# Three x tiles ahead of the first weights, and new orders of work for the first three units of a fused attention and expert layer

## The edit

- GpSimd waits for x tile 2 before it asks for head 0's weights (before: ahead of head 1's). The second half of head 1's weights comes in two quarters, and SyncE asks for x tile 4 when the first of them is there (before: when head 1's first half was there).
- Unit 0 is projected by halves of the features: q, k and v over features 0 to 1023, of tiles 0 to 2 and then of tile 3, and then q, k and v over the other half, 512 tokens wide. Before, each tile was projected by itself over all features.
- Unit 1 is projected by halves of the features too; unit 2 tile by tile (128 tokens wide); unit 4 takes the order by half blocks that unit 2 had.
- For q, k and v of units 0 to 2 there are three PSUM banks, so the scores of tiles x < 8 use two banks in place of three, and the first 8 attention outputs one bank in place of two.
- From tile 4 on, ScalarE writes the second half of the normalized tile, with bias -mean times rstd that VectorE computes.
- The steps at which statistics, norms and transposes stand, and the order of SyncE's transfers, are set anew. ScalarE does one Ln at its start.

```diff
 def score_bank(x):
-    return (4, 5)[x % 2] if x >= SC0[NU - 1] else (4, 5, 2)[x % 3]
+    return (4, 5)[x % 2] if x >= SC0[NU - 1] or x < 8 else (4, 5, 2)[x % 3]
 def score_bank_before(x):
...
@@ -64,40 +64,38 @@
 def av_bank(a):
-    return 6 if a >= 4 * (NU - 1) - 1 or a % 2 == 0 else 3
+    return 6 if a >= 4 * (NU - 1) - 1 or a < 8 or a % 2 == 0 else 3
...
-LN_STEPS = {(1, 2): (4, 0), (1, 3): (4, 1), (1, 5): (5, 0), (1, 6): (5, 1),
-            (1, 9): (6, 0), (1, 10): (6, 1), (2, 1): (7, 0), (2, 2): (7, 1)}
-X_STATS = {(0, 11): 4, (1, 3): 5, (1, 6): 6, (1, 9): 7,
-           (2, 2): 8, (2, 5): 9, (2, 9): 10, (3, 0): 11, (3, 5): 12,
-           (4, 0): 13, (4, 5): 14, (5, 0): 15}
-X_NORM = {(1, 0): 4, (1, 4): 5, (1, 7): 6, (1, 11): 7,
-          (2, 3): 8, (2, 6): 9, (2, 10): 10, (3, 2): 11, (3, 7): 12,
-          (4, 2): 13, (4, 7): 14, (5, 2): 15}
-def x_tiles_of(i):
-    return [t for (p, _), t in X_NORM.items() if p == i]
+LN_STEPS = {(2, 1): (5, 0), (2, 2): (5, 1), (2, 4): (6, 0), (2, 5): (6, 1),
+            (2, 7): (7, 0), (2, 8): (7, 1)}
+X_STATS = {(1, 8): 4, (2, 0): 5, (2, 2): 6, (2, 4): 7, (2, 7): 8,
+           (3, 0): 9, (3, 3): 10, (3, 6): 11, (4, 0): 12, (4, 3): 13,
+           (5, 0): 14, (5, 3): 15}
+X_NORM = {(1, 10): 4, (2, 1): 5, (2, 3): 6, (2, 6): 7, (2, 8): 8,
+          (3, 2): 9, (3, 5): 10, (3, 8): 11, (4, 2): 12, (4, 5): 13,
+          (5, 2): 14, (5, 5): 15}
 def done_at(i, k):
-    if i == 0:
+    if i in (0, 2):
         return k - 9 if k >= 9 else None
-    if i == 2:
+    if i == 1:
+        return {7: 0, 9: 1, 11: 2}.get(k)
+    if i == 4:
         return {5: 0, 7: 1, 11: 2}.get(k)
     return k // 4 if k % 4 == 3 else None
 def qkv_bank(g):
-    return 3 if g == 2 else g % 2
+    return (0, 1, 3)[g % 3] if g < 9 else g % 2
...
@@ -384,26 +389,40 @@
                             ).then_inc(st_out[t % 2], 16)
             e.dma_start(out=cbuf[:], in_=consts_t.ap()).then_inc(ld_const, 16)
-            for t in range(8):
-                if t == 4:
-                    e.wait_ge(ld_w[0][1], 16)
+            for t in range(4):
                 load_x(t)
-            for i in range(NU + 1):
-                if i >= 1:
-                    turn_v(i - 1)
+            turn_v(0)
+            e.wait_ge(ld_w1, 16)
+            for t in range(4, 9):
+                load_x(t)
+            turn_v(1)
+            turn_att(0)
+            for t in range(9, 12):
+                load_x(t)
+            turn_tokens(8)
+            load_x(12)
+            turn_v(2)
+            turn_att(1)
+            for t in range(9, 12):
+                turn_tokens(t)
+                load_x(t + 4)
+            turn_v(3)
+            turn_att(2)
+            turn_tokens(12)
+            turn_tokens(13)
+            turn_v(4)
+            turn_att(3)
+            turn_tokens(14)
+            turn_tokens(15)
+            for i in range(6, NU + 1):
+                turn_v(i - 1)
                 if i == NU:
...
-                if i >= 2:
-                    turn_att(i - 2)
-                for t in x_tiles_of(i):
-                    if t >= PE_TILES:
-                        turn_tokens(t)
-                    if t + 4 < NT:
-                        load_x(t + 4)
+                turn_att(i - 2)
...
@@ -429,12 +448,27 @@
         def pool_program(e):
             for h in range(H):
                 p = h % 2
-                if h == 1:
+                if h == 0:
                     e.wait_ge(ld_x[2], 16)
                 if h >= 2:
                     e.wait_ge(qkv_done, 3 * (AT[(h - 2, 3)] + 1))
                 for hh in range(2):
+                    if h == 1 and hh == 1:
+                        e.dma_start(
+                            out=wbf[:, 9216:10752]
+                            .rearrange("p (x f) -> p x f", f=384),
+                            in_=wqkv[1, 1024:1536, :]
+                            .rearrange("(x p) f -> p x f", p=128)
+                        ).then_inc(ld_w1, 16)
+                        e.dma_start(
+                            out=wbf[:, 10752:12288]
+                            .rearrange("p (x f) -> p x f", f=384),
+                            in_=wqkv[1, 1536:2048, :]
+                            .rearrange("(x p) f -> p x f", p=128)
+                        ).then_inc(ld_w[1][1], 16)
+                        continue
...
@@ -518,48 +552,86 @@
                 if k % 4 == 3:
                     ins.then_inc(qkv_done)
-            def project_first(k):
-                t, m = k // 3, k % 3
+            def part(to, m, c, x, n, o=0, first=True):
+                return e.matmul(to[:, o:o + n], wbf[:, 384 * c + 128 * m:
+                                                    384 * c + 128 * m + 128],
+                                R1[:, x + 512 * c + o:x + 512 * c + o + n],
+                                start=(c == 0 and first), stop=(c == 15))
+            def project_first():
+                e.wait_ge(xt_copied, 6)
+                e.wait_ge(ld_w[0][0], 16)
+                for m in range(3):
+                    for c in range(8):
+                        part(bank(qkv_bank(m)), m, c, 0, 384)
+                token_transposes(6)
+                token_transposes(7)
+                e.wait_ge(xt_copied, 7)
+                for m in range(3):
+                    for c in range(8):
+                        part(bank(qkv_bank(m)), m, c, 0, 128, 384, False)
+                e.wait_ge(xt_copied, 8)
+                e.wait_ge(ld_w[1][0], 16)
+                for m in range(3):
+                    for c in range(8, NCH):
+                        ins = part(bank(qkv_bank(m)), m, c, 0, 512)
+                    ins.then_inc(qkv_done)
+            def project_second(k):
+                m, half = (k % 6) // 2, k // 6
+                if k in (0, 2, 4):
+                    e.wait_ge(qkv_copied, m + 1)
+                if k == 0:
+                    e.wait_ge(ld_w[0][1], 16)
+                if k == 6:
+                    e.wait_ge(ld_w1, 16)
+                    e.wait_ge(ld_w[1][1], 16)
+                to = bank(qkv_bank(3 + m))
+                for c in range(8 * half + 4 * (k % 2), 8 * half + 4 * (k % 2) + 4):
+                    w = 6144 + 384 * c + 128 * m
+                    ins = e.matmul(to, wbf[:, w:w + 128],
+                                   R1[:, 512 * c:512 * c + 512],
+                                   start=(c == 0), stop=(c == 15))
+                if k in (7, 9, 11):
+                    ins.then_inc(qkv_done)
+            def project_third(k):
+                t, m = 4 + k // 3, k % 3
+                if k < 3:
+                    e.wait_ge(qkv_copied, 4 + m)
                 if m == 0:
                     e.wait_ge(xt_copied, 2 * t + 1)
-                if k == 0:
-                    e.wait_ge(ld_w[0][0], 16)
-                o = 128 * t
-                to = bank(qkv_bank(m))[:, o:o + 128]
                 for c in range(NCH):
                     if c == 8 and m == 0:
                         e.wait_ge(xt_copied, 2 * t + 2)
-                    if c == 8 and k == 0:
-                        e.wait_ge(ld_w[1][0], 16)
-                    w = 384 * c + 128 * m
-                    ins = e.matmul(to, wbf[:, w:w + 128],
-                                   R1[:, 512 * c + o:512 * c + o + 128],
-                                   start=(c == 0), stop=(c == 15))
-                if t == 3:
+                    ins = part(bank(qkv_bank(6 + m)), m, c, 8192, 128,
+                               128 * (t - 4))
+                if t == 7:
                     ins.then_inc(qkv_done)
-            def project_third(k):
+            def project_fifth(k):
...
-                if k in (0, 1):
-                    e.wait_ge(xt_copied, 11 + k)
-                if k in (4, 5):
-                    e.wait_ge(xt_copied, 11 + k)
+                if k in (0, 4):
+                    e.wait_ge(xd_moved[0], moved(k // 2))
+                    e.wait_ge(xd_moved[1], moved(k // 2 + 1))
...
-                to = bank(qkv_bank(g))[:, o:o + n]
                 for c in cs:
-                    w = 384 * c + 128 * m
-                    x = 8192 + 512 * c + o
-                    ins = e.matmul(to, wbf[:, w:w + 128], R1[:, x:x + n],
-                                   start=(c == 0), stop=(c == 15))
+                    ins = part(bank(qkv_bank(g)), m, c, 16384, n, o)
                 if k in (5, 7, 11):
                     ins.then_inc(qkv_done)
@@ -587,7 +659,7 @@
                 e.wait_ge(v_moved[i % 2], moved(i))
                 e.wait_ge(exp_done, SC0[i] + last + 1)
                 e.wait_ge(mask_done, a + 1)
-                if a >= 4 * (NU - 1) - 1:
+                if 1 <= a <= 8 or a >= 4 * (NU - 1) - 1:
                     e.wait_ge(att_done, a)
                 elif a >= 2:
...
@@ -618,15 +690,27 @@
             e.wait_ge(ld_const, 16)
             for g in range(6):
                 token_transposes(g)
-            for i in range(NU + 1):
+            project_first()
```

(85 more changed lines are left out.)

## The computation

```python
def _layernorm(x, eps=1e-5):
    m, v = x.mean(-1, keepdims=True), x.var(-1, keepdims=True)
    return (x - m) / sqrt(v + eps)

def attention(x):                       # 16 heads of 128, causal
    q, k, v = split(x @ w_qkv)          # w_qkv 2048 x 6144
    attn = softmax(where(causal, (q / sqrt(128)) @ k.T, -1e10))
    return concat(attn @ v) @ w_out     # w_out 2048 x 2048

def experts(x):                         # dense layer + 8 LoRA experts, top 2
    p = softmax(x @ router_w.T)
    w = top 2 of p, scaled to sum 1, zero elsewhere
    return x @ weight.T + 2.0 * sum_e w[e] * (x @ lora_A[e].T) @ lora_B[e].T

x = x + _layernorm(attention(_layernorm(x)))
x = x + _layernorm(experts(_layernorm(x)))
```

## The kernel as it stood

| | before |
|---|---|
| time, median of 3 runs | 1457.09 us |
| undisturbed runs | 1453.57 and 1457.09 us |
| the profiled execution's own time | 1451.87 us |
| its span (slowest core) | 1450.3 us |
| spans of the 8 cores | 1444.8 to 1450.3 us |
| TensorE matmuls busy | 1387.2 us, 96% |
| VectorE busy | 626.8 us, 43% |
| ScalarE busy | 509.0 us, 35% |

### One profiled run, no edit

How to read it: one execution, slowest core, us unless ns; L and a number is a source line. 1 busy time by engine, 2 the same in 40 slices (tenths; PEclk the granted TensorE clock), 3 DMA queues, 4 the chain that set the end, 5 groups by cost and what they waited for, 6 DMA issues and landing times.

```text
span 1450.3 us, 25936 instructions; the slowest of 8 cores (1444.8 to 1450.3 us)
## 1 busy us (share of the span) xinstructions
PE 1387.2 (96%) x8417; PEld 725.6 (50%) x8576; DVE 626.8 (43%) x1555; ACT 509.0 (35%) x883; POOL 50.6 (3%) x65
## 2 busy tenths in 40 slices
PE   3779999999999999999999999999999999999997
PEld 3544555555555555555555554554444444444443
DVE  4785333233333333333333333324454447566664
ACT  2424533534435344335345342452121222122222
POOL 1000000000000000000000001001000000000000
PEclk9999999999999999999999999999999999999999
DMA  9994814324135044154142246869942263233332
GB/s 192 233 214 72 102 24 59 45 44 59 25 58 67 16 66 59 23 66 56 27 59 42 44 63 88 113 113 173 187 105 78 88 103 88 88 102 116 89 95 95
DMA packets 188304, 124.48 MB, mean 86 GB/s; under 512 B 123664, under 2 KB 173456, under 8 KB 186256
## 3 DMA queue, kind: packets, MB, share of 16 engines
q1 hardware_dynamic: 135488, 79.79, 24.2%
q0 software_dynamic: 52688, 43.03, 21.8%
HBM read 119.67 MB, written 16.78 MB: 94 GB/s over the span
## 4 chain that ended last, share of the span: by engine, by line
PE 91%; DMA 3%; DVE 3%; issue 2%; ACT 1%; SPq 0%; DVEq 0%; POOL 0%; ACTq 0%; POOLq 0%
PE PS L516 41%; PE PS L701 15%; PE PS L611 15%; PE PS L597 8%; PE PS L578 8%; DMA R<-wqkv 2%; DVE sst L759 1%; DMA R<-R 1%; PE PS L712 1%; PE PS L724 1%; PE PS L536 1%; DVE R L775 1%; SPq L329 0%; PE PS L494 0%; ACT R L1026 0%
## 5 line engine op out<-in xcount | busy, mean ns | idle before, releaser
L516 PE MATMUL PS<-R 128*128 128x512 bf16 x2867 | 722.8, 380 | 4.6 <-issue 0.3
L1026 ACT ACTIVATE R<-PS,cbuf 128x512 bf16<-128x512 f32 (+3 forms) x640 | 383.4, 622 | 490.7 <-PE PS L578 481.3
L516 PEld LDWEIGHTS PS<-R 128*128 128x128 bf16 x2976 | 280.0, 98 | 280.5 <-issue 2.1
L701 PE MATMUL PS<-R 128*128 128x512 bf16 x998 | 226.5, 379 | 1.1
L611 PE MATMUL PS<-R 128*128 128x512 bf16 x1002 | 221.8, 379 | 1.9 <-DVE R L799 0.7
L578 PE MATMUL PS<-R 128*128 128x384 bf16 (+2 forms) x639 | 201.8, 348 | 2.4 <-ACT R L1026 1.5
L597 PE MATMUL PS<-R 128*128 128x129 bf16 x2176 | 165.4, 220 | 12.0 <-DMA R<-R 5.4
L597 PEld LDWEIGHTS PS<-R 128*128 128x128 bf16 x2176 | 141.8, 98 | 68.6 <-issue 16.7
L611 PEld LDWEIGHTS PS<-R 128*128 128x128 bf16 x1024 | 99.8, 98 | 119.6 <-issue 1.4
L701 PEld LDWEIGHTS PS<-R 128*128 128x128 bf16 x1024 | 98.9, 98 | 115.0
L807 DVE TENSOR_TENSOR R<-R,cbuf 128x128 bf16<-128x128 bf16 x256 | 56.4, 221 | 196.3 <-ACT R L1026 193.0
(11 more groups left out here) (57 smaller groups left out, 482.7 us busy)
## 6 DMA issues: line engine op xcount, KB each, us to landing
R<-wqkv POOLq DMA_DIRECT2D x32, 768.0 KB, 14.4
R<-x SPq DMA_DIRECT2D x16, 1024.0 KB, 7.6
R<-x SPq DMA_DIRECT2D x32, 512.0 KB, 5.1
out<-R SPq DMA_DIRECT2D x15, 1024.0 KB, 3.9
R<-w_out POOLq DMA_DIRECT2D x16, 512.0 KB, 13.3
R<-weightT POOLq DMA_DIRECT2D x8, 1024.0 KB, 39.7
R<-R SPq DMA_TRANSPOSE x152, 3.4
out<-R SPq DMA_DIRECT2D x4, 256.0 KB, 2.3
```

The costliest lines, as they stand in the source:

```text
L516: ins = e.matmul(to, wbf[:, w:w + 128], R1[:, x:x + 512], start=(c == 0), stop=(c == 15))
L701: e.matmul(to, x2T[t % 2][:, 128 * c:128 * c + 128], wT[:, 2048 * c + 512 * f:2048 * c + 512 * f + 512], start=(c == 0), stop=False)
L1026: e.activation(slot(x)[:, o:512], bank(score_bank(x))[:, o:512], AF.Exp, bias=EBIAS, scale=1.0).then_inc(exp_done)
```

## Expected

Only the head could give time back, its pace set by the order of DMA's bytes and VectorE's work per tile: 6 us plus perhaps 3 us of clock, less 2 us, about 7 of 1454; predicted 1447 us, range 1437 to 1457.

## Measured

Slower: a run takes 0.63% more time than it did.

The changed kernel took 1463.21 us in the median of 6 runs, the kernel before 1453.09 us; the ratio is 1.0063, with a 95% interval of 1.0047 to 1.0078: 9 us (1453 x 0.0063) slower. The profiled execution took 1463.47 us, its span is 1461.9 us.

A forecast was written before the change was run, and what follows sets the result against it.

The forecast's parts named there:

- the 7 us of forecast gain: Head of the program: 6 us and perhaps 3 us of clock, less 2 us, about 7 us of 1454.
- Unit 0 ends near 41 us.: Unit 0 works on the first half while the second arrives; 5.2 us of matmuls left, ending near 41 against 45 us.
- Unit 1 no longer stops for token transposes and ends near 55 us, when head 1's weights are in.: Unit 1 on TensorE: no stops for token transposes, its end near 55 us set by the arrival of head 1's weights.
- Tiles 4 to 7 come later, the last near 65 us: DMA of x tiles 4 to 7: later than before, the last near 65 us, with 14 MB loaded.
- Unit 3 starts near 76 us: After the last tile near 65 us, 6.5 us of work on it and 3.6 us of matmuls; 76 in place of 82.4 us.
- The shorter wait should mostly spare the half clock: Before unit 3, four wide matmuls took 1.91 us where eight take 1.89; sparing this half clock gives perhaps 3 us.
- Less 2 us for narrow matmuls and the single output bank.: A cost on TensorE from narrow matmuls and the single output bank, 2 us taken off the gain.
- The other side: Tiles 4 to 15 behind head 1's weights and the serial output bank hold units 2 and 4 longer: about 1462 us.

## Looking back

### Why the prediction was wrong

The prediction was 1447 us, 7 us faster; the kernel became 9 us slower. **The main cause is the order of ScalarE's and VectorE's work at the end of unit 2**, the projection of tiles 4 to 7. With ScalarE's copy of tile 7 put ahead of its work for tile 8, and VectorE's attention outputs put ahead of its projection copies, and nothing else changed, the kernel took 1455.4 us in one execution, against 1463; the copy alone gave 3.3 us. In a second pair of kernels (x tiles loaded ahead of the DMA transpose of unit 0's V in both) the same two orders took the time from 1465.8 to 1457.5 us. So 7 to 8 of the 9 us lost are in two orders, in a stretch of 12 us. That is half of the 16 us between forecast and measurement; what became of the 7 us of forecast gain is argued below and not shown by a run.

- *"Unit 0 ends near 41 us."* Right in kind: with work by halves of the features it ended at 42.2 us, before at 44.1.
- *"Unit 1 no longer stops for token transposes and ends near 55 us, when head 1's weights are in."* The first half is right: TensorE worked nearly without a break to 52.5 us. The end is wrong in the reason and the time. The weights held nothing up there. TensorE stood still from 52.5 to 57.0 us for the bank of the first attention output, because VectorE had the statistics of tile 4 ahead of it and tile 4 was not there before 53.0 us. Unit 1's last matmuls ended at 59.1 us, and unit 2's projection started at 63.3 us.
- *"Tiles 4 to 7 come later, the last near 65 us", after its 14 MB.* The bytes were not the limit: DMA was busy 0.80 of the time where it had been 0.90. Tile 4 was asked for at 45.2 us because SyncE's order put the DMA transpose of V, which needs unit 0's result, ahead of it; with the tiles first it was asked for at 40.4. Then VectorE set the pace, with the statistics of tiles 5, 6 and 7 at 61.8, 66.3 and 71.3 us.
- *"Unit 3 starts near 76 us", from the last tile's 6.5 us and 3.6 us of matmuls.* This is the step that failed. It added up the work of the last tile and left out what stands ahead of that work in each engine's order. Unit 3 started at 90.6 us, 14.6 us late. Some 6 us of that were lost before VectorE began tile 7 (at 71.3 us, where the forecast has it there at 65), the other 8 us behind it. Tile 7's second half waited for tile 8's half norm on ScalarE, and each attention output needed VectorE, which first took a projection that TensorE made after that output: 3.46, 1.55 and 1.48 us of waits in the last twelve, and half clock between them. Exchanging the two orders brought the start of unit 3 to 86.0 us, and that of unit 5 from 129.6 to 120.8.
- *"The shorter wait should mostly spare the half clock", 3 us.* The opposite. Waits of 4.5, 3.5 and 4.1 us were each followed by a stretch at half clock: the granted clock was 0.86, 0.86 and 0.91 from 36 to 145 us, where one stretch at 0.91 was before. The two levels show in 16 matmuls of one shape, 1.06 us and 1.91 us. So waits cost more than their length: up to 145 us TensorE was idle 48.3 us against 43.4 before, 5 us more, but unit 4's first attention output was computed at 143.8 us in place of 131.6, 12 us later. The other 7 us are matmuls that took longer: by these granted clocks TensorE was at half clock for some 27 us of that time, an estimate, and for some 7 us before.
- *"Less 2 us for narrow matmuls and the single output bank."* Mis-sized: for the first eight attention outputs, which share the single bank, TensorE waited 8.3 us, against 3.6 us before. How much of this is the bank and how much the orders is not measured, as no run gave the second bank back.
- The other side was named, with tiles behind head 1's weights and the single bank holding units 2 and 4, and 1462 us. That time lies outside the prediction's own range of 1437 to 1457 us and is close to the measured one, in part by luck: units 2 and 4 were held and the bank's waits are there, but tile 4 stood behind the transpose of V and not behind the weights, and the two orders are not named. They stood in the diff and were not followed instruction by instruction.

The remaining 2 us of the loss are not settled. With both orders exchanged TensorE is idle less than before (41.3 us up to 145 us), and the clock is still 0.86 in two stretches; the wait of about 5 us behind tile 4 and the half clock after it are the likeliest rest. The cores of that one execution speak for it: the four on which this wait was 2.5 to 3.2 us took 1447.1 to 1449.8 us, the four on which it was 4.5 to 5.0 us took 1452.6 to 1453.8 us. Even the first four are no faster than the cores of the kernel before (1444.8 to 1450.3 us), so the forecast gain of 7 us is not seen there either. Loading tiles 4 to 7 ahead of the transpose of V does not decide it, since that transpose then took 14.2 us and TensorE waited 6.7 us for it. Tile 4 alone ahead of it was not measured, and what that would bring stays open.

### What to carry to other kernels

When work is moved between steps, write down for the last piece of each stage what stands ahead of it on every engine it passes through, and what that waits for: a copy that TensorE needs belongs ahead of a norm whose result it needs 28 us later (81 and 109 us here). With a bank taken away, look at the orders again, because TensorE can then wait for an engine that itself waits for TensorE; that the missing bank made these orders cost more is likely and was not tested. Look behind each wait of TensorE for a slow stretch, since it can cost as much as the wait. It does not always come: waits of 3.5, 4.1 and 4.5 us had one behind them here, but one of 3.3 us in the kernel before and one of 3.5 us with tile 7's copy alone put first had full clock behind them (1.00 in the 4 us that follow), while one of 2.6 us in the kernel before had half clock (0.50 from 84 to 88 us).

### What the runs showed that was not expected

The DMA transpose of V stands in the same queue as the x tiles that SyncE asks for: behind four of them, of 1 MB each, it took 14.2 us, and the kernel was no faster (1465.8 against 1463 us) although tile 4 was asked for 5 us sooner. And with both orders at the end of unit 2 exchanged, the 4.6 us saved there grew to 8.8 us by unit 5: in unit 4 the wait for the turned tiles 10 and 11 was 3.1 us shorter, and the clock stayed at full (1.00 from 109 to 145 us, 0.91 in the change):

```profile
0.00:36.00 36.00, 12.39 (x88) 8.58 (x88) 17.36 (x29) 10.48 (x18) 4.64 (x9) 1.00 0.92 183
36.00:72.00 36.00, 28.61 (x221) 17.78 (x222) 17.36 (x41) 12.36 (x20) 0.00 (x0) 0.86 0.83 204
72.00:109.00 37.00, 30.59 (x269) 21.02 (x267) 26.95 (x66) 19.35 (x32) 0.00 (x0) 0.86 0.89 204
109.00:145.00 36.00, 32.12 (x222) 18.36 (x220) 23.18 (x58) 20.32 (x36) 0.00 (x0) 1.00 0.59 119
```

These are the windows of the kernel with both orders exchanged (from and to, length, then busy us and count of TensorE matmuls, weight loads, VectorE, ScalarE and GpSimd, granted clock, DMA share, GB/s): TensorE is busy 30.6 us from 72 to 109 us, 5 us more than in the change.
